# f16 halves of the probabilities and of V, and transposes by transfers, in a fused graph block

### Which function is being tuned?

```python
# x: (64, 128, 384) f32; adj: (64, 128, 128) f32, zeros and ones. D = 384, 12 heads of 32.
h = relu(layernorm(x))
for l in range(2):                                     # the graph block, two layers
    u = h @ h.T / sqrt(D)
    delta = softmax(u) * adj
    attn = delta / (delta.sum(-1) + 1e-10)
    ctx = (attn * upper) @ (h @ Wl[l].T + bl[l]) + diag(attn) * (h @ Ws[l].T + bs[l]) \
        + (attn * lower) @ (h @ Wr[l].T + br[l])
    h = relu(layernorm(ctx, eps=1e-12) * ln_w[l] + ln_b[l])
x = x + h
h = relu(layernorm(x))                                 # the attention block
q, k, v = heads(h @ Wq + bq), heads(h @ Wk + bk), heads(h @ Wv + bv)
s = where(adj > 0, q @ k.T / sqrt(32) + beta * adj, -9e15)
out = x + join(softmax(s) @ v)
```

### What does the change do?

- The probabilities are scaled by 1024 and split into an f16 high half (ScalarE, one instruction for a row group of three heads) and a low half (VectorE, one instruction). Each of the four row groups is transposed by one transfer on SyncE's queue. TensorE's transposes and ScalarE's copies of them out of PSUM go.
- V is left scaled by 64, and split into f16 halves by ScalarE and VectorE. The product with the probabilities is three f16 products for each head in place of one in f32; the scale goes out in the copy of the output.
- V's bias enters the same PSUM sum by one more f16 matmul of 384 columns.
- h2 is normalised by GpSimd.
- Twelve stages; every engine's order within a step, the assignment of banks and SyncE's order are new. `ctx`, `scaled`, `o_rows` and `y_rows` share storage, `adj_cut` and `adj_bias` too, `x_mid` has three slots.
- At the start the adjacency of the attention block, its constants and the last weights are loaded later, in pieces; the first layer's biases are issued by SyncE, not ScalarE.

```diff
 # TensorE
-        def transpose_probs(dst, r, s, done):
-            for k in range(KT):
-                last = nc.tensor.transpose(dst[:, k * S:(k + 1) * S], probs[s][:, r, k, :], ident[:, :])
-            last.then_inc(done, 1)
-
-        def apply_probs(dst, k, s):
-            for r in range(ROWS):
-                h = k * ROWS + r
-                last = nc.tensor.matmul(dst[r * HD:(r + 1) * HD, k * S:(k + 1) * S],
-                                        v_rows[s][:, h * HD:(h + 1) * HD], probsT[s][:, r, k, :], start=True, stop=True)
-            return last
+        def project_values(dst, h, done):
+            nc.tensor.matmul(dst[:, 0:D], bv_ones[:, :], bv_part[:, :], start=True, stop=False)
+            for k in range(KT):
+                for a, b in ((HI, HI), (HI, LO), (LO, HI)):
+                    last = nc.tensor.matmul(dst[:, 0:D], h[:, a, k, :], w_part[b][:, VW, k, :], start=False,
+                                            stop=(k == KT - 1 and (a, b) == (LO, HI)))
+            last.then_inc(done, 1)
...
+        def apply_probs(dst, s, done):
+            for k in range(KT):
+                for a, b in ((HI, HI), (HI, LO), (LO, HI)):
+                    for r in range(ROWS):
+                        h = k * ROWS + r
+                        last = nc.tensor.matmul(dst[r * HD:(r + 1) * HD, k * S:(k + 1) * S],
+                                                v_half[s][a][:, h * HD:(h + 1) * HD], probsT[s][:, r, b, k, :],
+                                                start=((a, b) == (HI, HI)), stop=((a, b) == (LO, HI)))
+            last.then_inc(done, 1)
 # SyncE, for each of the four row groups r
+        def transpose_probs(dst, src, r, landed):
+            sp.dma_start_transpose(dst[:, r, :, :, :].rearrange("p a k n -> p (a k) n"),
+                                   src[:, r, :, :].rearrange("p a n -> p (a n)")).then_inc(landed, 16)
 # ScalarE, for each of the four row groups, one shown
-                nc.scalar.activation(probsT[p[8]][:, 2, :, :], tiles(bank[1]), ACT.Copy).then_inc(pT_made[2], 1)
+                nc.scalar.activation(v_half[p[7]][HI][:, :], bank[6][:, 0:D], ACT.Copy).then_inc(v_hi_made, 1)
+                nc.scalar.activation(prob_halves[p[7]][:, 2, HI, :], probs[p[7]][:, 2, :, :].rearrange("p k n -> p (k n)"), ACT.Copy, scale=P_SCALE).then_inc(p_hi_made[2], 1)
 # VectorE, the low half for each of the four row groups, one shown
-                nc.vector.scalar_tensor_tensor(v_rows[p[8]][:, :], bank[7][:, 0:D], 1.0 / W_SCALE, bv_rows[:, :],
-                                               ALU.mult, ALU.add).then_inc(v_made, 1)
-                nc.vector.tensor_scalar(h_rows[1][p[7]][:, :], x_mid[p[7]][:, :], neg_mean[2][p[7]][:, :], rstd[2][p[7]][:, :],
-                                        ALU.add, ALU.mult).then_inc(h_made[1], 1)
+                nc.vector.tensor_tensor(v_half[p[7]][LO][:, :], bank[6][:, 0:D], v_half[p[7]][HI][:, :], ALU.subtract).then_inc(v_made, 1)
+                nc.vector.scalar_tensor_tensor(prob_halves[p[7]][:, 2, LO, :], probs[p[7]][:, 2, :, :].rearrange("p k n -> p (k n)"), P_SCALE,
+                                               prob_halves[p[7]][:, 2, HI, :], ALU.mult, ALU.subtract).then_inc(p_lo_made[2], 1)
 # GpSimd
+                nc.gpsimd.tensor_scalar(h_rows[1][p[11]][:, :], x_mid[(t - 11) % 3][:, :], neg_mean[2][p[11]][:, :], rstd[2][p[11]][:, :],
+                                        ALU.add, ALU.mult).then_inc(h_made[1], 1)
```

More of the change, by code:

```diff
@@ L70, in graph_block_program @@
     diag = [two(f"diag{i}", [128, 1]) for i in range(2)]
-    diag_junk = [sb(f"diag_junk{i}", [128, S]) for i in range(2)]
+    diag_junk = [sb(f"diag_junk{i}", [128, S], BF16) for i in range(2)]
     deltaT = [two(f"deltaT{i}", [128, 2, S]) for i in range(2)]
@@ L74, in graph_block_program @@
     ctx = [two(f"ctx{i}", [128, D]) for i in range(2)]
+    scaled, o_rows, y_rows = ctx, ctx[0], ctx[1]
     den = [two(f"den{i}", [128, 2]) for i in range(2)]
-    o_rows, y_rows, x_mid = two("o_rows", [128, D]), two("y_rows", [128, D]), two("x_mid", [128, D])
-    scaled = [two(f"scaled{i}", [128, D]) for i in range(2)]
+    x_mid = [sb(f"x_mid_{s}", [128, D]) for s in range(3)]
     row_sum = [two(f"row_sum{i}", [128, 1]) for i in range(3)]
@@ L89, in graph_block_program @@
     kT = [[sb(f"kT_{s}_hi", [128, KT, S], F16), sb(f"kT_{s}_lo", [128, KT, S], F16)] for s in range(2)]
-    v_rows = two("v_rows", [128, D])
-    adj_cut, adj_bias = two("adj_cut", [128, S]), two("adj_bias", [128, S])
+    v_half = [[sb(f"v_{s}_hi", [128, D], F16), sb(f"v_{s}_lo", [128, D], F16)] for s in range(2)]
+    bv_part, bv_ones = sb("bv_part", [64, D], F16), sb("bv_ones", [64, 128], F16)
+    adj_bias = two("adj_bias", [128, S])
+    adj_cut = adj_bias
     scores = two("scores", [128, ROWS, KT, S])
@@ L95, in graph_block_program @@
     p_sum, p_recip = two("p_sum", [128, KT, ROWS]), two("p_recip", [128, KT, ROWS])
-    probsT = two("probsT", [128, ROWS, KT, S])
+    prob_halves = two("prob_halves", [128, ROWS, 2, KT * S], F16)
+    probsT = two("probsT", [128, ROWS, 2, KT, S], F16)
     w_room = sb("w_room", [128, RAW_SLOTS, KT, D])
     w_raw = [w_room[:, i] for i in range(RAW_SLOTS)] + [
-        b[s][:, 0:3].rearrange("p r t n -> p r (t n)") for b in (scores, probs, probsT) for s in range(2)]
+        b[s][:, 0:3].rearrange("p r t n -> p r (t n)") for b in (scores, probs) for s in range(2)][:3]
+    w_raw += w_raw[0:3]
     late = [w_room[:, i // KT, i % KT, :] for i in range(RAW_SLOTS * KT)]
@@ L133, in graph_block_program @@
     s_done, s_made, s_nbias_made = sem("s_done"), sem("s_made", ROWS), sem("s_nbias_made", ROWS)
[L134 removed]
+    p_made, p_hi_made, p_lo_made = sem("p_made", ROWS), sem("p_hi_made", ROWS), sem("p_lo_made", ROWS)
+    pT_landed = [sem(f"pT_landed{r}_", 2) for r in range(ROWS)]
+    v_hi_made, bv_hi_made, bv_made = sem("v_hi_made"), sem("bv_hi_made"), sem("bv_made")
     pv_done, oT_made, o_done = sem("pv_done"), sem("oT_made"), sem("o_done")
@@ L147, in slots @@
     def slots(t):
-        return [(t - k) % 2 for k in range(11)]
+        return [(t - k) % 2 for k in range(12)]
     def run_steps(eng, step):
@@ L174, in _, with load_biases, load_norm_constants @@
     def _(sp):
+        def load_biases(l):
+            for m, b in ((LEFT, bl), (RIGHT, br), (SELF, bs)):
+                sp.dma_start(bias3[:, l, m, :], row(b, l)).then_inc(biases_loaded[l], 16)
+        def load_norm_constants(l):
+            for dst, src in ((gain, ln_w), (shift, ln_b)):
+                sp.dma_start(dst[:, l, :], row(src, l)).then_inc(norm_consts_loaded[l], 16)
         def load_attention_constants():
@@ L194, in step @@
                 for i in range(2):
[L195 to L200, removed]
+                    sp.dma_start(adj_in[0][i][:, :], rows_of(adj, i)).then_inc(adj_loaded[0][i], 16)
+                load_biases(0)
+                load_norm_constants(0)
+            if on[11]:
+                if not all(on):
+                    sp.wait_ge(y_out_made, n[11])
+                sp.dma_start(rows_of(out, t - 11), y_out[p[11]][:, :]).then_inc(out_stored[p[11]], 16)
             if on[3]:
@@ L203, in step @@
                     sp.wait_ge(low_made[0], n[3])
+                    sp.wait_ge(proj_done[0][SELF], n[5])
                 transpose_halves(hT[0][p[3]], halves[0][p[3]], hT_landed[0][p[3]])
-            if on[5] and t >= 7:
-                sp.wait_ge(adj_bias_made, n[7])
-                sp.dma_start(adj_in[2][p[5]][:, :], rows_of(adj, t - 5)).then_inc(adj_loaded[2][p[5]], 16)
+            if is_step(t, 4):
+                load_weights(sp, 3, 6)
+                for i in range(2):
+                    sp.dma_start(adj_in[2][i][:, :], rows_of(adj, i)).then_inc(adj_loaded[2][i], 16)
+                load_biases(1)
+                load_norm_constants(1)
+                load_attention_constants()
+            if is_step(t, 5):
+                sp.wait_ge(w_lo_made, 1)
+                load_weights(sp, 6, 7)
+            if is_step(t, 6):
+                sp.wait_ge(w_lo_made, 2)
+                load_weights(sp, 7, 8)
+            if is_step(t, 7):
+                sp.wait_ge(w_lo_made, 3)
+                load_weights(sp, 8, 9)
             if on[5]:
-                sp.dma_start(x_in[1][p[5]][:, :], rows_of(x, t - 5)).then_inc(x_loaded[1][p[5]], 16)
+                sp.dma_start(adj_in[1][p[5]][:, :], rows_of(adj, t - 5)).then_inc(adj_loaded[1][p[5]], 16)
             if on[7]:
@@ L213, in step @@
             if on[5]:
-                sp.dma_start(adj_in[1][p[5]][:, :], rows_of(adj, t - 5)).then_inc(adj_loaded[1][p[5]], 16)
+                sp.wait_ge(low_made[1], n[5])
+                transpose_halves(hT[1][p[5]], halves[1][p[5]], hT_landed[1][p[5]])
             if on[0] and t >= 2:
-                sp.wait_ge(h_made[0], n[2])
+                if not all(on):
+                    sp.wait_ge(h_made[0], n[2])
```

(207 more changed lines are left out.)

603 lines of the change are left out of this document (214 added, 389 removed).

### What does the profiler show before the change?

The page is one execution under the profiler, slowest core; times in us unless marked ns, Lnnn a source line. Parts: engine busy times, 40 slices in busy tenths (PEclk is TensorE's granted clock), DMA queues, the critical chain, the costliest instruction groups (busy, mean ns, idle before and its releaser), DMA issues.

```text
span 1369.4 us, 38951 instructions
## 1 busy us (share of the span) xinstructions
PE 1316.8 (96%) x14080; PEld 937.9 (68%) x14080; DVE 1093.3 (80%) x4297; ACT 963.5 (70%) x3917; POOL 385.3 (28%) x907
## 2 busy tenths in 40 slices
PE   1889999999999999999999999999999999999996
PEld 1566776777777777677677677677677777777764
DVE  2778788888888888888888888878888888888874
ACT  3457677777777777777777777767777777776675
POOL 2423233223223223323313323323322322322210
PEclk9999999999999999999999999999999999999997
DMA  9232232323323223223223223222232323322210
GB/s 268 63 62 67 67 73 69 67 70 76 64 67 77 67 63 81 62 63 82 61 63 83 66 64 77 68 66 73 73 64 69 77 65 65 77 67 52 61 40 25
DMA packets 215217, 98.10 MB, mean 72 GB/s; under 512 B 161008, under 2 KB 215024, under 8 KB 215024
## 3 DMA queue, kind: packets, MB, share of 16 engines
q1 hardware_dynamic: 213104, 92.85, 28.1%
q10 hardware_dynamic: 1920, 2.75, 0.8%
HBM read 45.22 MB, written 12.58 MB: 42 GB/s over the span
## 4 chain that ended last, share of the span: by engine, by line
PE 93%; DVE 2%; ACT 1%; DMA 1%; SPq 1%; issue 0%; ACTq 0%; POOL 0%; POOLq 0%; DVEq 0%
PE bank L242 47%; PE bank L251 14%; PE bank L266 6%; PE bank L267 6%; PE bank L280 6%; PE bank L260 5%; PE bank L286 4%; PE bank L274 3%; PE bank L292 1%; DMA hT<-halves 1%; DVE w_lo L564 1%; PE bank L316 1%; PE bank L299 0%; DVE scores L590 0%; SPq L159 0%
## 5 line engine op out<-in xcount | busy, mean ns | idle before, releaser
L242 PE MATMUL bank<-w_hi,hT 128*128 128x384 f16 x2688 | 711.6, 328 | 0.6 <-DVE proj L664 0.6
L242 PE MATMUL bank<-w_lo,hT 128*128 128x384 f16 x1344 | 440.5, 328 | 0.0
L242 PEld LDWEIGHTS bank<-w_hi,hT 128*128 128x128 f16 x2688 | 264.0, 98 | 176.7 <-issue 16.3
L423 ACT ACTIVATE probs<-scores,s_nbias 128x128 f32<-128x128 f32 x768 | 296.2, 388 | 0.0
L251 PE MATMUL bank<-hT,w_hi 128*128 128x128 f16 x2304 | 202.1, 220 | 2.4 <-DMA hT<-halves 1.9
L590 DVE CUSTOM_DVE_ANT_0 scores<-bank,adj_bias 128x128 f32<-128x128 f32 x768 | 180.2, 283 | 23.0 <-PE bank L274 23.0
L251 PE MATMUL bank<-hT,w_lo 128*128 128x128 f16 x1152 | 198.3, 220 | 0.0
L242 PEld LDWEIGHTS bank<-w_lo,hT 128*128 128x128 f16 x1344 | 132.0, 98 | 83.0 <-issue 15.6
L251 PEld LDWEIGHTS bank<-hT,w_hi 128*128 128x128 f16 x2304 | 181.1, 99 | 3.9 <-DMA hT<-halves 3.1
L830 POOL TENSOR_SCALAR var_eps<-sq_sum,den 128x1 f32<-128x1 f32 x64 | 16.9, 264 | 564.1 <-ACT sq_junk L534 564.1
L423 ACT ACTIVATION_READ_ACCUMULATOR probs<-scores,s_nbias 128x1 f32 x768 | 144.6, 188 | 0.0
(11 more groups left out here) (112 smaller groups left out, 2635.5 us busy)
## 6 DMA issues: line engine op xcount, KB each, us to landing
x_in<-in_x SPq DMA_DIRECT2D x128, 192.0 KB, 2.5
adj_in<-in_adj SPq DMA_DIRECT2D x192, 64.0 KB, 2.1
out<-w_room SPq DMA_DIRECT2D x64, 192.0 KB, 2.0
hT<-halves SPq DMA_TRANSPOSE x192, 2.5
w_room<-in_L_gnn_Wl ACTq DMA_DIRECT2D x1, 576.0 KB, 4.6
w_room<-in_L_gnn_Wr ACTq DMA_DIRECT2D x1, 576.0 KB, 6.5
w_room<-in_L_gnn_Ws ACTq DMA_DIRECT2D x1, 576.0 KB, 8.0
scores<-in_L_gnn_Wl SPq DMA_DIRECT2D x1, 576.0 KB, 9.8
```

The lines of the kernel that those rows point to most:

```text
L242: last = nc.tensor.matmul(dst[:, 0:D], h[:, a, k, :], w_part[b][:, n, k, :], start=(k == 0 and (a, b) == (HI, HI)), stop=(k == KT - 1 and ...
L423: last = nc.scalar.activation(probs[s][:, r, k, :], scores[s][:, r, k, :], ACT.Exp, bias=s_nbias[s][:, r, k:k + 1], scale=A_SCALE, accum_o ...
```

### What were the times without the change?

| | before |
|---|---|
| measured time, median of 3 | 1374.13 us (1373.51 to 1375.85) |
| the profiled execution | 1371.17 us, span 1369.4 us |
| TensorE (PE) | 1316.8 us busy (96%) |
| VectorE (DVE) | 1093.3 us busy (80%) |
| ScalarE (ACT) | 963.5 us busy (70%) |
| GpSimd (POOL) | 385.3 us busy (28%) |
| mean granted TensorE clock | 0.99 |

### What did the forecast say?

The prediction took TensorE to bound the kernel, saving about 86 us to need 19.0 us an item; with waits, 64 steps of 19.3 us are 1235 us, plus 68 us of filling and draining about 1303 us, range 1278 to 1342.

### Did it help?

Change in run time: -5.6%.

The changed kernel takes 1296.85 us (1296.28 to 1298.0, 4 runs) against 1374.41 us for the kernel before in the same comparison: a ratio of 0.9436, 95% interval 0.9419 to 0.9452, 77.6 us less. The profiled execution has a span of 1294.6 us at a mean granted clock of 0.988.

The account below looks back on a forecast made before the run.

Parts of the forecast that it names:

- The main cause: On TensorE, the transposes of the probabilities, 6% of the span by the chain, go whole: 82 us.
- The product of the probabilities with V: On TensorE, 2304 f16 matmuls replace 1536 passes that take 55 us, giving back about 14 us.
- V's bias, the term that was mis-sized: On TensorE, 64 added matmuls of 384 columns at 0.16 us each cost 10 us.
- Waits through VectorE: TensorE needs 19.0 us an item, VectorE 18.65; waits between engines in fixed order make the step 19.3 us.
- Filling and draining: Outside the 64 steps, 68 us stay: the deeper pipeline adds some, smaller first loads take some away.
- The strongest way to end slower: Four further transposes queue on SyncE, products wait, a step grows to 21 us, about 1412 us; chance of slower 0.05.

### Why was the prediction right, and which of its terms was wrong?

**The main cause.** The change makes the kernel 77.6 us faster because TensorE, which is busy without a gap in both kernels, no longer transposes the probabilities. With twelve such transposes an item put back into the changed kernel, and nothing waiting for them, it took 1380.62 us, and the gain was gone. In the kernel before, eight of the twelve taken out were enough for 50.0 us of gain, with the old order and the old ten stages. The transposes cost 1.30 us an item by the starts of the matmuls, 83 us in 64 items; the prediction had 82 us from the chain of waits. This step was right.

**The product of the probabilities with V.** The prediction had f16 halves give back 14 us. In the timelines the product and the scores took 1.64 us before and take 1.42 us now, so about 0.2 us an item, 13 us. The size was right; that the halves and not the new order bring it, no run shows. The trace has two matmuls for each f32 product of this kind (1536 for 768), and the three f16 products in their place (2304) took no longer than those two.

**V's bias, the term that was mis-sized.** The prediction priced the matmul by its 384 columns, 0.16 us, 10 us in all. It costs 0.36 us an item, 23 us. It uses 64 rows of the array between products that use 128, and each change costs 0.10 us: the transpose ahead is followed after 0.21 us and not 0.11, the bias matmul after 0.26 us and not 0.16. With the same bias over 128 rows the two intervals were 0.11 and 0.17 us, and the kernel took 1286.3 us; without the bias matmul it took 1279.34 us and the step fell by 0.35 us. The Trainium skill, in TensorEngine Tiling (Array Packing), section Tiling Modes, says that a change of tiling mode drains TensorE. This trace agrees: 0.10 us at the bias, and 0.10 us ahead of the product with V, where the two f32 matmuls before it are followed after 0.74 us and not 0.64 us; only the first was tried by a run of its own.

**Waits through VectorE, the step that failed.** The prediction expected TensorE to need 19.0 us an item, VectorE to be 98% of it, and 0.3 us to be lost to waits, for a step of 19.3 us. The step is 19.25 us, but with no such loss: TensorE is busy for 1059.96 of 1060 us. What made 19.0 into 19.25 was mostly the bias matmul's 0.20 us of drains. Two errors, one too low and one too high, nearly cancelled, so that the step came out within 0.05 us is in part luck. VectorE was also priced too high, 18.65 us an item where 17.98 us was measured. One part is that its durations overlap: a low half of 128x384 has a mean of 0.55 us, but two in a row start 0.47 us apart, 0.3 us an item for the four:

```profile
709.10 0.55 DVE L682 SCALAR_TENSOR_TENSOR prob_halves<-probs,prob_halves 128x384 f16<-128x384 f32 x1
709.57 0.55 DVE L685 SCALAR_TENSOR_TENSOR prob_halves<-probs,prob_halves 128x384 f16<-128x384 f32 x1
```

Another, which the prediction had overlooked, is that the instruction that takes the diagonal (128x128, two an item) fell from a mean of 374 to 282 ns, 0.2 us an item; it is faster only where it no longer runs beside one instruction of GpSimd, as the last section shows. ScalarE was put near 15.4 us an item and needs 14.6 us (804.4 of the 1060 us); it was 14.8 us before, and far from the step each time. With h2 back on VectorE the middle of the kernel ran at the same rate (12171 and 12173 matmuls in 1060 us), so VectorE did not pace the step; that kernel lost 8.9 us while the pipeline emptied.

**Filling and draining.** The prediction kept these at 68 us, with a deeper pipeline and smaller first loads against each other. By the steps above it went from 67.0 to 62.6 us, and TensorE's first matmul from 27.5 us to 15.5 us. No run separated the two.

**The strongest way to end slower** was that seven transposing transfers an item in one queue would hold TensorE up, with a step of 21 us. The transfers did nearly double the DMA share, from 0.29 to 0.56, but a transpose of the probabilities landed 2.8 us after its issue (median), and TensorE waited for them three times, 10.1 us in all. With twelve stages that latency fits; no run tried the transfers with fewer.

The time of 1296.85 us lies 6 us under the 1303 us forecast, inside its range of 1278 to 1342 us.

### What carries over to other kernels?

When one engine is busy without a gap, price work on it by the distance between starts of neighbouring instructions, and that of the others too: mean durations count overlaps twice. Look at the spread of a duration before its mean is explained, for a mean can hide two groups. On TensorE look at the rows and columns of a small product and of its neighbours, for a matmul of another shape pays for both changes of shape on top of its columns; here filling the bias matmul up to 128 rows took 10.5 us off for nothing. Transposes that bind TensorE can go to transfers when the pipeline is deep enough for their latency (twelve stages were, here), but look at the ends of the kernel as well as at the step, for what is free while the pipeline is full can cost something while it empties.

### What did the runs show of the hardware that was not expected?

- A change between 128 and 64 rows of the array put 0.10 us between two matmuls, and filling up the rows took it away. The timeline has the same 0.10 us at a change from 128 to 32 columns, which no run took away.
- A transposing transfer took the 16 DMA engines longer than a plain one of the same size. The page of the profile gives the queue's share of their time, before and then after:

```profile
q1 hardware_dynamic: 213104, 92.85, 28.1%
```

```profile
q1 hardware_dynamic: 418624, 144.20, 54.8%
```

  The queue took 28.1% of 1369.4 us before, 385 us, and 54.8% of 1294.6 us after, 709 us. The packets in the trace tell the kinds apart. Those of 256 bytes are 768 for each transposing transfer (147456 before for 192 transfers, 344064 after for 448), and their times, added up and divided by 16 engines, are 196 us before and 502 us after: 306 of the 324 us of growth. That is 1.02 us a transfer before and 1.12 us after, while 192 KB in the 128 packets of 1536 bytes of a plain transfer came to 0.65 and 0.68 us. The plain ones go to or from HBM and the transposing ones from SBUF to SBUF, so the two differ in more than the transpose. The time from issue to landing hardly shows it (KB each where known, and the median in us):

```profile
x_in<-in_x SPq DMA_DIRECT2D x128, 192.0 KB, 2.6
...
probsT<-prob_halves SPq DMA_TRANSPOSE x256, 2.8
```

  The Trainium skill, in Advanced Engine Details and Errata, section X-Bar Transpose (TRN2), calls transposing transfers as fast as regular ones: the landing times agree within 0.2 us, the engines' time does not.
- VectorE's multiply-and-reduce of 128x128 for the diagonal was slow beside GpSimd's normalisation of 128x384, which starts at 700.30 us here:

```profile
700.30 0.66 POOL L799 TENSOR_SCALAR h_rows<-x_in,neg_mean,rstd 128x384 f32<-128x384 f32 x1
...
700.61 0.49 DVE L575 CUSTOM_DVE_ANT_0 diag_junk<-delta,ident 128x128 f32<-128x128 f32 x1
```

  Minimum, median and maximum in ns, before and then after:

```profile
L575 DVE CUSTOM_DVE_ANT_0 diag_junk<-delta,ident x128: 271/280/615, 32.0 to 1330.9; 128x128 f32<-128x128 f32 x128
...
L605 DVE CUSTOM_DVE_ANT_0 diag_junk<-delta,ident x128: 275/282/287, 29.4 to 1254.8; 128x128 bf16<-128x128 f32 x128
```

  In the kernel before 59 of the 128 ran while that instruction of GpSimd did, with a median of 493 ns, and the other 69 took 273 ns. In the kernel after none did, and they took 282 ns. So the fall of the mean from 374 to 282 ns goes with the new order, and not with the discarded product's new type, bf16 for f32. No run moved this instruction alone.
